# Group norm sums, softmax and projection additions placed between the depthwise taps of the next image

## What was changed

The closing group norm and the softmax no longer stand at the end of an image's pass. On VectorE the softmax is cut into five parts, which stand behind the taps numbered in `SM_SLOTS` of the first unit of the next image's first chunk; on TensorE and ScalarE it follows the v products of that chunk. The last addition and the statistics of the image before (`prev`, two images behind `head`) stand behind tap 5 of that same unit, and its group norm is spread over the first chunk and the beginning of the second. In every chunk the third addition of the chunk before moves from behind tap 3 to behind tap 5 of the first unit (taps count from 0), and the first addition moves from between the units to behind tap 1 of the second unit (tap 3 in an image's first chunk). Two small products of the softmax go to the bank `pC[1]` in place of `pP`. The last image's softmax stays where it was, ahead of the closing pass. The amount of arithmetic is the same.

```diff
@@ -61,6 +61,8 @@
 CHUNK_TURNS = 5
+LAST_ADD = 5
+SM_SLOTS = (1, 2, 3, 5, 7)
 TURNS = CHUNK_TURNS * NCH + 4
@@ -175,8 +177,10 @@ turn, group_turn: the numbering of the uses of the bank pV
+        at = (i, k)
         start = 2 if isinstance(b, int) and b == 0 else TURNS * b
-        at = (i, k)
+        if not isinstance(b, int) or b > 1:
+            start = start - 2 + (at >= (0, 2)) + (at >= (0, 4))
...
-        return TURNS * b + 2 * TURNS - 2 + n
+        return turn(b + 2, 0, 2 + 2 * n) - 1
@@ -200,14 +204,14 @@ passes
-        body(0, None, 1 if B > 1 else None)
+        body(0, None, None, 1 if B > 1 else None)
         if B > 2:
-            body(1, 0, 2)
+            body(1, 0, None, 2)
         if B > 3:
             with eng.Fori(2, B - 1) as b:
-                body(b, b - 1, b + 1)
+                body(b, b - 1, b - 2, b + 1)
         if B > 1:
-            body(B - 1, B - 2, None)
+            body(B - 1, B - 2, B - 3 if B > 2 else None, None)
         last(B - 1)
@@ -453,22 +457,24 @@ TensorE
             def softmax(b):
                 pe.wait_ge(sm_v, b * SMV + 1)
-                pe.matmul(pP[:, 0:W], fold[:], nr, start=True, stop=True).then_inc(sm_p, 1)
+                pe.matmul(pC[1][:, 0:W], fold[:], nr, start=True, stop=True).then_inc(sm_p, 1)
...
-                pe.matmul(pP[:, 0:4], nr, qcols, start=True, stop=True).then_inc(sm_p, 1)
+                pe.matmul(pC[1][:, 0:4], nr, qcols, start=True, stop=True).then_inc(sm_p, 1)
...
-            def body(head, tail, nxt):
+            def body(head, tail, prev, nxt):
                 for i in range(NCH):
                     products(head, i, 4)
+                    if tail is not None and i == 0:
+                        softmax(tail)
                     if tail is not None:
                         attend(tail, i, 0, pC)
...
+                        if i == 0 and prev is not None:
+                            group_sum(prev, u, g1_v, group_turn(prev, u, True))
                         if u == 0:
                             convolve(head, i, tail)
...
-                if tail is not None:
-                    for n in range(2):
-                        group_sum(tail, n, g1_v, group_turn(tail, n, True))
-                softmax(head)
 
             def last(b):
...
+                if b:
+                    for n in range(2):
+                        group_sum(b - 1, n, g1_v, group_turn(b - 1, n, True))
+                softmax(b)
@@ -659,9 +667,11 @@ ScalarE
-            def body(head, tail, nxt):
+            def body(head, tail, prev, nxt):
                 for i in range(NCH):
                     move_yv(head, i)
+                    if tail is not None and i == 0:
+                        softmax(tail)
                     if tail is not None:
                         move_o(tail, i, 0, pC, (o,))
...
+                        if i == 0 and prev is not None:
+                            move_sum(u, group_turn(prev, u, True))
+                            if u == 1:
+                                group_root(group_turn(prev, 1, True), g1_a)
...
-                if tail is not None:
+            def last(b):
+                if b:
                     for n in range(2):
-                        move_sum(n, group_turn(tail, n, True))
-                    group_root(group_turn(tail, 1, True), g1_a)
-                softmax(head)
-
-            def last(b):
+                        move_sum(n, group_turn(b - 1, n, True))
+                    group_root(group_turn(b - 1, 1, True), g1_a)
+                softmax(b)
@@ -728,7 +742,7 @@ VectorE
-            def depthwise(b, i, u, halfway=None):
+            def depthwise(b, i, u, between):
...
-                    if k == 3 and halfway is not None:
-                        halfway()
+                    between(k)
@@ -798,49 +811,55 @@
-            def softmax(b):
+            def softmax(b, part):
                 base = b * SMV
...
+                if part == 0:
+                    at_least(dve, av_done, b * NCH * 4)
+
+                    dve.wait_ge(sq_used, (b + 1) * NCH * 4)
+                    dve.tensor_reduce(nr, pN.rearrange("p (r w) -> p w r", r=2), AX_X, ALU.add).then_inc(sm_v, 1)
+                elif part == 1:
+                    dve.wait_ge(sm_p, b * SMP + 1)
+                    dve.tensor_copy(n2, pC[1][:, 0:W]).then_inc(sm_v, 1)
+                elif part == 2:
+                    dve.wait_ge(sm_a, b * SMA + 1)
+                    dve.tensor_scalar(nr, nr, NORM_EPS, None, ALU.max).then_inc(sm_v, 1)
...
+                elif part == 3:
+                    dve.wait_ge(sm_p, b * SMP + 2)
+                    dve.tensor_copy(rq[:], pC[1][:, 0:4]).then_inc(sm_v, 1)
+                    dve.wait_ge(sm_a, b * SMA + 2)
...
+                else:
+                    dve.wait_ge(sm_a, b * SMA + 6)
+                    dve.reciprocal(rq[:], es[:]).then_inc(sm_v, 1)
...
@@ -852,40 +871,54 @@
-            def body(head, tail, nxt):
+            def body(head, tail, prev, nxt):
                 turns = [group_turn(head, n, False) for n in range(2)]
                 for i in range(NCH):
-                    def finish_last_rows():
-                        if i and tail is not None:
+                    def in_first_unit(k):
+                        if i and tail is not None and k == LAST_ADD:
                             add(tail, i - 1, 2)
                             take_stats1(tail, i - 1)
-
-                    depthwise(head, i, 0, finish_last_rows)
+                        if i == 0 and prev is not None and k == LAST_ADD:
+                            add(prev, NCH - 1, 2)
+                            take_stats1(prev, NCH - 1)
+                        if i == 0 and tail is not None and k in SM_SLOTS:
+                            softmax(tail, SM_SLOTS.index(k))
+                        if i == 1 and prev is not None and k == 6:
+                            gn1_part(prev, 2)
+
+                    def in_second_unit(k):
+                        if tail is not None and k == (3 if i == 0 else 1):
+                            add(tail, i, 0)
+                        if i == 0 and prev is not None and k == 0:
+                            gn1_part(prev, 0)
+
+                    depthwise(head, i, 0, in_first_unit)
...
-                    if tail is not None:
-                        add(tail, i, 0)
...
-                    depthwise(head, i, 1)
+                    depthwise(head, i, 1, in_second_unit)
                     if tail is not None:
                         add(tail, i, 1)
+                    if i == 0 and prev is not None:
+                        gn1_part(prev, 1)
...
-                if tail is not None:
-                    add(tail, NCH - 1, 2)
-                    take_stats1(tail, NCH - 1)
+
+            def last(b):
+                if b:
+                    add(b - 1, NCH - 1, 2)
+                    take_stats1(b - 1, NCH - 1)
                     for part in range(3):
-                        gn1_part(tail, part)
-                softmax(head)
-
-            def last(b):
+                        gn1_part(b - 1, part)
+                for part in range(5):
+                    softmax(b, part)
```

More of the change, by code:

```diff
@@ new lines, in softmax @@
+                if part == 0:
[8 more added lines that the diff above has]
+                    dve.tensor_scalar(nr, nr, NORM_EPS, None, ALU.max).then_inc(sm_v, 1)
+                    dve.wait_ge(sm_v, base + 3)
+                    dve.reciprocal(nt, nr).then_inc(sm_v, 1)
+                    dve.wait_ge(sm_v, base + 4)
+                    dve.tensor_tensor(nt, n2, nt, ALU.mult).then_inc(sm_v, 1)
+                    dve.wait_ge(sm_v, base + 5)
+                    dve.tensor_tensor(nt, nt, nr, ALU.add).then_inc(sm_v, 1)
+                    dve.wait_ge(sm_v, base + 6)
+                    dve.tensor_scalar(nt, nt, 0.5, NORM_EPS, ALU.mult, ALU.max).then_inc(sm_v, 1)
+                    dve.wait_ge(sm_v, base + 7)
+                    dve.reciprocal(nr, nt).then_inc(sm_v, 1)
+                    dve.wait_ge(sm_v, base + 8)
+                    dve.tensor_scalar(nr, nr, tmp_col[:, 0:1], None, ALU.mult).then_inc(sm_v, 1)
+                elif part == 3:
+                    dve.wait_ge(sm_p, b * SMP + 2)
+                    dve.tensor_copy(rq[:], pC[1][:, 0:4]).then_inc(sm_v, 1)
+                    dve.wait_ge(sm_a, b * SMA + 2)
+                    dve.wait_ge(sm_v, base + 10)
+                    for n in range(HEADS):
+                        c = slice(n * W, (n + 1) * W)
+                        dve.scalar_tensor_tensor(out=logits[:, c], in0=pS[n % 2][:, (n // 2) * W:(n // 2 + 1) * W],
+                                                 scalar=rq[:, n:n + 1], in1=rk_all[:, c], op0=ALU.mult,
+                                                 op1=ALU.mult).then_inc(sm_v, 1)
+                    dve.wait_ge(sm_v, base + 14)
```

(10 more changed lines are left out.)

## The computation

```python
# _gn: group norm over 32 groups of channels
x = x + L0(_gn(x))             # layer 0, the change acts here
x = x + L1(_gn(x))             # layer 1: fractional Fourier transforms, untouched

def L0(x):                     # b=8, c=192, h=w=128, 4 heads
    qkv = conv2d(conv2d(x, w_qkv), w_dw, groups=3 * c, pad=1)   # 1x1, then depthwise 3x3
    q, k, v = split(qkv, 3, axis=1)
    q, k, v = [_to_heads(t) for t in (q, k, v)]                 # (b, head, w, 48 * h)
    q = q / max(norm(q, axis=-1), 1e-12)
    k = k / max(norm(k, axis=-1), 1e-12)
    attn = softmax(einsum('bnwd,bnvd->bnwv', q, k) * temperature)   # 128 x 128 for each head
    out = einsum('bnwv,bnvd->bnwd', attn, v)
    return conv2d(back_to_channels(out), w_proj)                # 1x1
```

## The kernel as it stood

| | |
|---|---|
| time, median of 3 | 9148.28 us (9139.6 to 9148.81) |
| profiled execution | 9158.38 us, span 9156.8 us |
| TensorE busy | 7447.7 us, 81% of the span |
| VectorE busy | 6968.4 us, 76% |
| ScalarE busy | 4047.0 us, 44% |
| depthwise taps on VectorE | 4899.5 us in 4096 instructions, 1275 ns each |
| mean granted clock of TensorE | 0.877 |
| layer 0, one image in the middle (2340 to 3140 us) | 800 us: PE 675.73, DVE 711.20, ACT 384.98, clock 0.92 |

### Profiler output for the unedited kernel

The page is one execution under the profiler, slowest core; times in us unless marked ns, Lnnn a source line. Parts: engine busy times, 40 slices in busy tenths (PEclk is TensorE's granted clock), DMA queues, the critical chain, the costliest instruction groups (busy, mean ns, idle before and its releaser), DMA issues. The chain is left out here.

```text
span 9156.8 us, 134879 instructions
## 1 busy us (share of the span) xinstructions
PE 7447.7 (81%) x50084; PEld 3688.6 (40%) x50084; DVE 6968.4 (76%) x6439; ACT 4047.0 (44%) x6533; POOL 435.6 (5%) x774
## 2 busy tenths in 40 slices
PE   5888888888788788878878887888888866788566
PEld 2434444444344444434444443444433223377222
DVE  7998998999899899989979997886166666623444
ACT  3554444455444444544444454543477752233000
POOL 0000000000000000000000000000012221000000
PEclk9888998999899899989989998998767668999788
DMA  3111221222212122221212211112556535565999
GB/s 101 41 40 55 65 69 49 77 70 63 63 60 70 49 73 70 63 63 60 70 49 74 70 60 46 52 43 68 148 143 156 151 83 138 128 84 80 304 352 343
DMA packets 356232, 879.21 MB, mean 96 GB/s; under 512 B 87342, under 2 KB 148191, under 8 KB 335967
## 3 DMA queue, kind: packets, MB, share of 16 engines
q1 hardware_dynamic: 283998, 598.79, 24.1%
q0 software_dynamic: 52224, 172.28, 6.7%
q10 hardware_dynamic: 19456, 100.68, 2.8%
HBM read 586.06 MB, written 285.47 MB: 95 GB/s over the span
## 5 line engine op out<-in xcount | busy, mean ns | idle before, releaser
L742 DVE SCALAR_TENSOR_TENSOR dwo<-y,wdw,dwo 128x1016 f32<-128x1016 f32 (+1 forms) x4096 | 4899.5, 1275 | 25.0 <-ACT dwo L568 16.0
L308 PE MATMUL py<-xA,wqA 128*128 128x512 f32 (+2 forms) x2640 | 1288.8, 658 | 276.6 <-ACT xB L539 256.6
L559 ACT ACTIVATE y<-py 128x512 f32<-128x512 f32 (+2 forms) x1056 | 589.0, 583 | 1309.8 <-PE py L319 802.2
L659 ACT ACTIVATE sq<-dwo 128x1024 f32<-128x1024 f32 x512 | 541.5, 1058 | 1273.2 <-PE pS L371 692.0
L380 PE MATMUL pS<-dwo 48*128 48x128 f32 x8192 | 635.2, 315 | 369.7 <-DVE dwo L742 369.7
L319 PE MATMUL py<-xB,wqB 64*128 64x512 f32 (+2 forms) x2640 | 887.8, 655 | 39.9 <-ACT y L559 24.5
L380 PEld LDWEIGHTS pS<-dwo 48*128 48x128 f32 x8192 | 573.9, 220 | 568.4 <-DVE dwo L742 461.2
L308 PEld LDWEIGHTS py<-xA,wqA 128*128 128x128 f32 (+1 forms) x2640 | 410.1, 188 | 912.1 <-issue 753.0
L1736 PE MATMUL pp<-ct,w2s 96*128 96x512 f32 x768 | 448.0, 746 | 230.5 <-DMA pxA<-x 230.4
L568 ACT ACTIVATE dwo<-y,wdw 128x1024 f32<-128x1024 f32 x512 | 557.5, 1139 | 0.0
L434 PE MATMUL pP<-o,wp 128*128 128x512 f32 x928 | 459.8, 618 | 84.4 <-ACT o L629 84.4
(11 more groups left out here) (226 smaller groups left out, 8423.1 us busy)
## 6 DMA issues: line engine op xcount, KB each, us to landing
rA<-x_in SPq DMA_DIRECT2D x138, 512.0 KB, 4.6
x<-rA SPq DMA_DIRECT2D x128, 512.0 KB, 2.8
fxA<-x SPq DMA_DIRECT2D x128, 512.0 KB, 4.3
pxA<-x SPq DMA_DIRECT2D x64, 1024.0 KB, 29.3
out<-pxA ACTq DMA_DIRECT2D x64, 1024.0 KB, 9.7
xA<-x_in SPq DMA_DIRECT2D x112, 512.0 KB, 4.0
sA<-x_in POOLq DMA_DIRECT2D x112, 512.0 KB, 4.2
rB<-x_in SPq DMA_DIRECT2D x276, 128.0 KB, 4.7
```

The source lines that it names most:

```text
L308: return pe.matmul(out, w, xA[:, s, c * W:(c + k) * W], start=start, stop=not start)
L559: act.activation(y[:, t, r0:r0 + k, :], py[n % 2][:, 0:k * W], ACT.Copy).then_inc(y_moved, 1)
L659: act.activation(sq[:], dwo[:, t].rearrange("p r w -> p (r w)"), ACT.Square).then_inc(sq_ready, 1)
L742: dve.scalar_tensor_tensor(out=out, in0=y[:, t, dh:dh + R, lo + dw - 1:hi + dw - 1], scalar=wdw[:, t, 3 * dh + dw:3 * dh + dw + 1], in1=ou ...
```

## Measured

New time over old: 0.9577, so faster.

The changed kernel takes 8770.9 us (median of 4, 8751.77 to 8790.65) against 9148.55 us: the ratio is 0.9577, 95% interval 0.9534 to 0.962. It is faster by 4.2%, some 380 us.

What follows compares the result with a forecast made beforehand. It took a VectorE-TensorE loop, 48.1 us a chunk, as the bound. 184 us of waits and 60 for the softmax made about 245 us, plus some 35 for the clock: 8870 us predicted, range 8740 to 8970.

Steps and rivals of the forecast that it cites:

- the third addition's place: Inside an image the VectorE-TensorE loop closes through this addition in the first unit; two tap pairs later its 1.45 us wait goes.
- The wait itself: VectorE's wait for the third addition's projection: 284.3 us in 112 over the run, of which 184 us inside images would go.
- the clock: A shorter TensorE wait may keep its clock up, products taking 2.06 us instead of 2.68: some 35 us counted.
- over 100 us as a chance: The gain from TensorE keeping its clock up after a shorter wait could exceed 100 us, against some 35 counted.
- Moving the first addition: Moving this addition inside the chunk gains nothing, as nothing waited for it.
- The softmax between the taps: At an image's end, the next image's first q by k products come 8.5 us earlier; seven images give 60 us.
- The sum: About 245 us from the third addition's wait and the softmax, with some 35 us more for TensorE's clock.
- The way to slower: Softmax parts before later taps hold VectorE up some 30 us an image, no gain inside images: 9360 us; slower 0.06.

## Review

### Why the forecast had the direction and the place right and two sizes wrong

- **The main cause is the third addition's place.** The prediction said that the loop between VectorE and TensorE closes through that addition in the middle of the first unit of taps, where VectorE waited 1.45 us for the projection, and that two tap pairs later the wait would go. With nothing but that addition and the statistics behind it moved, the kernel took 8804.07 us, 343 us less than the kernel before; a chunk inside an image fell from 47.77 to 44.51 us. The whole change took 8770.9 us. VectorE's wait for that projection, 284.3 us in 112 waits before, is a single wait of 8.6 us in the changed kernel.
- **The wait itself was sized at 184 us, and the clock at 35; the clock is the term that was too small.** Inside images 2 to 8, behind each image's first chunk (105 chunks), VectorE waited 189 us for the third projection before and not at all after the change: that term was right. It waited 244 us for the second projection before and 88 after; the prediction had counted no gain there. These 156 us are over four times the 35 that it allowed for TensorE's clock; it had named over 100 us as a chance, outside its sum. Before, TensorE stood still for 2.46 us until the first unit was done, and the 32 products of q by k behind that took 2.68 us in one chunk, at a mean granted clock of 0.74 (1.00 is 2.4 GHz, 0.50 would be 1.2 GHz), where a group without a wait took 2.06 us at 1.00. Of 256 such groups in the profile 101 took over 2.3 us before, 19 in the changed kernel, where that wait is 0.94 us in one chunk. TensorE's way from the q by k products of the first unit to the end of the second projection became 1.6 us shorter in the mean (22.2 to 20.6 in the 105 chunks), and VectorE's wait at its end shrank with it.
- **That TensorE's speed did this, and not the moved addition by itself, was shown apart.** An experiment that left all additions in place, and only gave TensorE two more products to do while it stood waiting for the first unit, was 154 us faster than the kernel before: the wait ahead of the q by k products became 0.75 us, and 26 of 256 groups were slow. The Trainium skill, "TensorE: Matmul & The Clock Gate", section "Loop structure matters more than you think", says: "Whether your matmuls stay warm is determined by **your loop nest**". The trace agrees: the move of the third addition alone, one VectorE operation and the statistics behind it, changed the number of slow groups from 101 to 29 of 256.
- **Moving the first addition: forecast as nothing, and it is nothing.** With that alone the kernel took 9151.17 us, ratio 1.0004 (0.9986 to 1.0021).
- **The softmax between the taps was forecast at 60 us, seven images at 8.5 us each; that term was too large.** It had TensorE take the next image's first q by k products some 8.5 us earlier. With both additions at their old places inside the images and only the softmax and the group norm dealt out, the kernel took 9113.24 us, ratio 0.9975 (0.9954 to 0.9996): some 23 us. The step from an image to the next fell from 82.5 to 76.6 us in its profile, and that six times, not seven: after the first image, which has no image behind it to attend, it stayed at 67 us. The mechanism was named rightly, as the second softmax part does wait for TensorE (12.97 us after the change), but the gap of some 40 us on VectorE turned almost wholly into other waits: TensorE stood 6.10 and 12.77 us for softmax parts that now stand behind taps, and VectorE 11.57 us for the second projection of the new chunk. The softmax goes through three engines in turn, and with taps between VectorE's parts it did not get shorter but longer: from its first product on TensorE to its last, 22.8 us in place of 14.1. The prediction had counted nothing for that.
- **The sum** was 280 us where 378 were measured (9148.55 less 8770.9): about 120 us too little for the clock, and 20 to 40 too much for the softmax (39 us by the steps from image to image, 23 by the experiment). The two errors are of opposite sign, so the total came out closer than its terms. Three readings behind the sum were slightly off: of the seven long waits at an image's end six are 14.3 us and one is 9.3, which leaves 189 us inside the images and not 184; TensorE, put down as busy to about 3133 at that image's end, was done with the chunk's work at 3128.8; and the two times put down for the first q by k products, 3174.10 and 3165, are 9.1 us apart and not 8.5.
- **The way to slower did not come about.** In it the softmax parts held VectorE up by more than the old gap; the step between images is shorter by 6.5 us after the change.

### What to carry to other kernels

Where two engines release each other in a loop, look for the wait from which one engine runs on without pause to the release of the other, and move just that instruction back until its input is there; moving one that had no wait gave nothing here. When TensorE is on that loop, count its slow groups of products behind its waits as well: here the speed regained was worth nearly as much as the wait (156 and 189 us). The long chain across engines at an image's end was hardly hidden by spreading it over other work, as that work's next step needs the chain's result: look first at who needs it.

### What was not expected of the hardware

More work for TensorE made the kernel faster: two products more in each chunk, 1.88 us, brought 154 us, and TensorE's busy time over the run did not grow (7433.7 us with them, 7447.7 without). Of 104 groups of q by k products behind a wait of 2.4 to 2.5 us, 78 were slow; of 104 behind 0.7 to 0.8 us, none. What decided that the other 26 of the first 104 kept their 2.06 us or so is not shown. After the change the waits for VectorE rarely slow TensorE inside an image (4 slow groups in the 105 chunks, 80 before), but its wait for ScalarE's normalised rows, mostly 1.75 us, often still does: in 78 of 128 chunks the four products of 128 x 512 behind it took over 2.5 us, in place of 1.98. That goes with the two lengths of the chunks after the change: in images 2 to 7 a chunk in which they took over 2.5 us is 45.2 us long in the mean, another one 43.6.
